# A recommender tower with pairwise products: product 68 moves from GpSimd to VectorE, which reads ScalarE's copy

### Which function is being tuned?

```python
e = jnp.stack([tbl_0[ids[:, 0]], ..., tbl_39[ids[:, 39]]], axis=1)      # 512 x 40 x 32
vi, vj = e[:, _I_IDX, :], e[:, _J_IDX, :]                               # all pairs i < j
z = jnp.einsum('bke,kef,bkf->bk', vi, W, vj)                            # 512 x 780
h = jnp.concatenate([z, dense_ctx], axis=1)                             # 512 x 796
h = jnp.maximum(h @ W_top1 + b_top1, 0.0)                               # 512
h = jnp.maximum(h @ W_top2 + b_top2, 0.0)                               # 256
y = h @ W_top3                                                          # 1
```

### Which lines change?

Operation 68 moves from `POOL_OPS` to `COPIED_OPS`, and `VECTOR_ORDER` has one "w" more, between those of products 67 and 69. ScalarE copies the same operations in the same order as before, since it copies those of both lists. TensorE's order and the banks are the same. What the semaphores count is worked out from the lists: `by_vector` is one more from 68 on, `by_pool` one less, and the sum over 68 and 69 has no GpSimd product any more.

```diff
 VECTOR_ORDER = ("pppppppppppppppppppwpppppwpwpwpwwpwwpwwwwwpwwwwpwwpwwpwwwwwwwwwwwwwwwwwwwwwwwwwwwwwwwwwwwwwwwwwwwwww"
-                "awwawwwawwwwwwwwawwwwwwawwaaawwwwww")
+                "awwwawwwawwwwwwwawwwwwwawwaaawwwwww")
...
-POOL_OPS = [68, 72, 78, 88, 92, 94]
-COPIED_OPS = [26, 28, 32, 34, 37, 39, 43, 47, 50, 52, 60, 62, 65, 67, 77, 90]
+POOL_OPS = [72, 78, 88, 92, 94]
+COPIED_OPS = [26, 28, 32, 34, 37, 39, 43, 47, 50, 52, 60, 62, 65, 67, 68, 77, 90]
```

More of the change, by code:

```diff
@@ L105 @@
 VECTOR_ORDER = ("pppppppppppppppppppwpppppwpwpwpwwpwwpwwwwwpwwwwpwwpwwpwwwwwwwwwwwwwwwwwwwwwwwwwwwwwwwwwwwwwwwwwwwwww"
-                "awwawwwawwwwwwwwawwwwwwawwaaawwwwww")
+                "awwwawwwawwwwwwwwawwwwwwawwaaawwwwww")
 SCALAR_ORDER = "IIIIIIoLoIILoLoooLooLooozLccccLzcc1cLcczc111cLcczccccLczccccz"
-POOL_OPS = [68, 72, 78, 88, 92, 94]
-COPIED_OPS = [26, 28, 32, 34, 37, 39, 43, 47, 50, 52, 60, 62, 65, 67, 77, 90]
+POOL_OPS = [72, 78, 88, 92, 94]
+COPIED_OPS = [26, 28, 32, 34, 37, 39, 43, 47, 50, 52, 60, 62, 65, 67, 68, 77, 90]
 SCALAR_ONE_HOTS = [8, 13, 19, 24, 26, 27, 28, 29, 31, 32, 35]
```

### What did one profiled run look like?

The page is one execution under the profiler, slowest core; times in us unless marked ns, Lnnn a source line. Parts: engine busy times, 40 slices in busy tenths (PEclk is TensorE's granted clock), DMA queues, the critical chain, the costliest instruction groups (busy, mean ns, idle before and its releaser), DMA issues.

```text
span 192.4 us, 3365 instructions
## 1 busy us (share of the span) xinstructions
PE 177.0 (92%) x1360; PEld 55.1 (29%) x1360; DVE 147.1 (76%) x141; ACT 91.1 (47%) x80; POOL 118.6 (62%) x106
## 2 busy tenths in 40 slices
PE   0799979994999999999999999999699999999994
PEld 0133333321333322322322223232122222223441
DVE  0779999887989978898789788987758868783500
ACT  3567999999899822443325405340132124210421
POOL 3877887787877877787777777887924022800000
PEclk9999999999999999999999999999999999999999
DMA  4999501000000187000000000000000000000000
GB/s 140 292 407 372 204 7 17 18 11 13 13 17 10 19 271 243 14 14 10 10 14 14 14 14 14 15 10 14 7 3 0 0 3 0 0 0 3 0 0 0
DMA packets 7191, 10.72 MB, mean 56 GB/s; under 512 B 2036, under 2 KB 4728, under 8 KB 7176
## 3 DMA queue, kind: packets, MB, share of 16 engines
q1 hardware_dynamic: 4104, 8.93, 13.0%
q0 software_dynamic: 3072, 1.58, 4.7%
HBM read 10.49 MB, written 0.00 MB: 55 GB/s over the span
## 4 chain that ended last, share of the span: by engine, by line
POOL 55%; PE 26%; issue 16%; DMA 1%; ACT 1%; DVE 0%; POOLq 0%; ACTq 0%
POOL rows L378 54%; PE z_ps L613 7%; PE ring_ps L596 7%; PE ring_ps L620 7%; PE ring_ps L656 4%; POOL prod L314 1%; DMA idx<-ids 1%; ACT copied L426 1%; ACT h L459 0%; PE ring_ps L583 0%; PE ring_ps L662 0%; DVE y_sb L523 0%; POOLq L314 0%; ACTq L425 0%
## 5 line engine op out<-in xcount | busy, mean ns | idle before, releaser
L378 POOL DMA_INDIRECT rows<-table,idx x96 | 104.2, 1085 | 31.4 <-issue 28.9
L314 DVE TENSOR_TENSOR prod<-ring_ps,emb 128x1024 f32<-128x1024 f32 x78 | 92.9, 1220 | 21.9 <-PE ring_ps L596 21.7
L596 PE MATMUL ring_ps<-emb,wall 32*128 32x512 f32 (+1 forms) x400 | 62.2, 639 | 4.2 <-DVE prod L314 1.5
L613 PE MATMUL z_ps<-prod,consts_sb 128*32 128x512 f32 x400 | 50.0, 600 | 1.6 <-POOL prod L314 1.6
L426 ACT ACTIVATE copied<-ring_ps 128x1024 f32<-128x1024 f32 x22 | 22.5, 1025 | 56.7 <-PE ring_ps L596 56.7
L596 PEld LDWEIGHTS ring_ps<-emb,wall 32*128 32x128 f32 (+1 forms) x400 | 17.2, 183 | 43.3 <-DVE prod L314 21.7
L620 PE MATMUL ring_ps<-zt,w_sb 128*128 128x512 f32 x56 | 27.2, 615 | 0.0
L314 POOL TENSOR_TENSOR prod<-copied,emb 128x1024 f32<-128x1024 f32 x6 | 14.1, 2366 | 18.6 <-ACT copied L426 18.5
L402 ACT ACTIVATE distance<-ids,vocab 128x2048 f16<-128x2048 f16 x11 | 22.0, 2000 | 3.3 <-PE ring_ps L570 2.7
L405 ACT ACTIVATE one_hot<-distance,vocab 128x2048 bf16<-128x2048 f16 x11 | 22.0, 2002 | 0.4
L481 DVE TENSOR_SCALAR one_hot<-ids,vocab 128x2048 bf16<-128x2048 f16 x25 | 18.3, 771 | 2.3 <-PE ring_ps L570 1.5
(11 more groups left out here) (25 smaller groups left out, 56.6 us busy)
## 6 DMA issues: line engine op xcount, KB each, us to landing
w_sb<-w SPq DMA_DIRECT2D x1, 1792.0 KB, 8.1
rows<-table,idx POOLq DMA_INDIRECT x96, 2.4
table<-hot_table SPq DMA_DIRECT2D x2, 640.0 KB, 5.0
table<-hot_table SPq DMA_DIRECT2D x2, 512.0 KB, 4.2
wall<-w_pairs SPq DMA_DIRECT2D x1, 640.0 KB, 9.8
wall<-w_pairs SPq DMA_DIRECT2D x1, 576.0 KB
wall<-w_pairs SPq DMA_DIRECT2D x1, 512.0 KB, 8.3
w_sb<-w SPq DMA_DIRECT2D x1, 512.0 KB, 9.2
```

Source lines behind the costliest of these rows:

```text
L314: return eng.tensor_tensor(prod[:, o % RING_P], products, emb[:, slots:slots + 1, :].to_broadcast([P, 2, BATCH]), ALU.mult)
L378: nc.gpsimd.indirect_dma_start(rows[:, k, c, r, :], None, tables[f], bass.IndirectOffsetOnAxis(ap=idx[:, c, f:f + 1], axis=0)).then_inc(ga ...
L596: mm = nc.tensor.matmul(pair(("map", g), i // 2)[:, i % 2, :], wall[own, g, :], emb[own, stream, :], start=True, stop=True)
L613: mm = nc.tensor.matmul(z_ps[DIM * g:DIM * (g + 1), :], sel[:, m, :], prod[:, t // 2 % RING_P, t % 2, :], start=m == 0, stop=last)
```

### How long did it take before?

| | before |
|---|---|
| median of 3 runs | 195.17 us (194.7 to 195.27) |
| time of the profiled execution | 194.21 us |
| span of the profiled execution | 192.4 us |
| TensorE matmuls busy | 177.0 us (92%) |
| VectorE busy | 147.1 us (76%) |
| ScalarE busy | 91.1 us (47%) |
| GpSimd busy | 118.6 us (62%) |
| granted TensorE clock | 1.00 |

### What was predicted before the run?

Up to 138.69 us the end was taken as set by GpSimd's gathers and product 68, then TensorE. Removing 1.64 us and adding 0.61 gave -1.03, so 195.17 - 1.03 = 194.14 us, range 193.2 to 195.1.

### Did it help?

Change in run time: -0.59%.

| | before | after |
|---|---|---|
| median of 20 runs each | 194.73 us (193.89 to 195.62) | 194.09 us (192.87 to 231.53) |
| time / span of the profiled execution | 194.21 / 192.4 us | 192.98 / 191.2 us |
| TensorE / VectorE busy | 177.0 / 147.1 us | 176.9 / 148.2 us |
| ScalarE / GpSimd busy | 91.1 / 118.6 us | 91.0 / 116.4 us |

The ratio after to before is 0.9941, 95% interval 0.9916 to 0.9967; the predicted time was 194.14. The ratio leaves out executions more than 1.5% above the fastest of their own kernel, which are five of the changed kernel at 195.8 to 196.3 us and two at 231 us, and none of before, so it flatters the change.

The account below looks back on a forecast made before the run.

Parts of the forecast that it names:

- The wait that goes: TensorE's stall before the sum over 68 to 71, waiting for GpSimd's product 68, is removed: 1.64 us.
- The new stall at the map of 72 and 73: TensorE waits there for VectorE's later product 70, whose bank it needs: 0.61 us, bounds 0.44 and 1.07.
- the two delays between engines: Copy's end to waiting product, 0.09 us, and product's end to waiting matmul, 0.07, both within the new stall.
- GpSimd's product 72: Takes 68's place behind the gathers, ends at 138.93 us; TensorE wants it at 140.58, so 1.65 of cover.
- The lock: The GpSimd gather begun during VectorE's product 68 from an SBUF copy lasts 0.38 us longer, covered, so no price.
- The rival in which the product waits for the gather: VectorE's product 68 stands until the running gather ends at 129.83; gain only 0.63 us, 194.54; chance 0.06.
- The sum at full clock: Kernel's end: removed wait plus new stall, -1.64 + 0.61 = -1.03 us, profiled span 192.4 to 191.4.
- I take the difference over to it: Applies the profiled execution's -1.03 us to the timed median before, 195.17, which is 0.96 above the profiled time.
- larger gain, because GpSimd is later: Rival: later gathers in timed runs make the removed stall 1.64 + 0.96 us; 193.18 us; chance 0.14.
- Slower: the removed wait isn't there, and the new one is: Rival: gathers end earlier in timed runs, only the new stall stays; pure loss of 0.61, 195.78 us; chance 0.07.
- break-even: In the slower rival, gain and loss cancel if the gathers end 1.03 us earlier, at 135.04.

Follow-up runs that it names:

- e2: Changed kernel with VectorE's add of layer 1 moved from in front of product 70 to behind it; ratio to before 0.9925.
- e3: Changed kernel, but VectorE multiplies product 68 straight from PSUM and ScalarE's copy of it is left out; ratio to before 0.9932.
- e12: Changed kernel plus six half-width matmuls of zero weights, three in each of TensorE's idle gaps near 43 and 46 us; median 193.66 us.
- e11: Kernel before plus six half-width matmuls of zero weights, three in each of TensorE's idle gaps near 43 and 46 us; median 194.44 us.
- e4: Kernel before with the last two of the 96 gathers left out, their rows loaded early by SyncE; 192.23 us at full clock, 195.36 at 0.98.
- e5: Changed kernel with the last two of the 96 gathers left out, their rows loaded early by SyncE; 193.35 us at full clock, 196.19 at 0.98.
- e10: Changed kernel with product 68 straight from PSUM, plus six half-width zero-weight matmuls in TensorE's two idle gaps; median 192.82 us, ratio to before 0.9908.
- e1: The changed kernel run again, nothing altered; ratio to before 0.9985 (0.9944 to 1.0026), 193.41 us at full clock.
- e7: Kernel before with the four transposes of turn 8 (near 117 us) done five times over; 194.64 us at full clock, 197.07 at 0.98.
- e8: Changed kernel with the four transposes of turn 8 done five times over; 195.16 us at full clock, 197.88 at 0.98.
- e9: Changed kernel with VectorE's add behind product 70, plus nine full-width zero-weight matmuls in TensorE's two idle gaps; 197.58 us.

### Why was the prediction right in its steps, and how its sum was put on the wrong base?

- **The wait that goes** (1.64 us): right. Gone in the profile after, and gone in every variant that frees GpSimd's queue.
- **The new stall at the map of 72 and 73** (0.61 us, bounds 0.44 and 1.07): right in place and cause, 0.72 measured from start to start. The 0.11 between them are the two delays between engines: copy 68 ended at 128.01 + 1.02 = 129.03 and product 68 began 0.14 later, not 0.09; product 70 ended at 132.04 + 1.23 = 133.27 and the map began 0.13 later, not 0.07. e2 and e3 each take most of the stall away by the link that the working named.
- **GpSimd's product 72**: forecast from 136.57 to 138.93, measured 136.31 to 138.70. With everything in this execution 0.3 us earlier, that is the forecast.
- **The lock**: forecast 0.38 more for the gather, measured 1.38 - 0.95 = 0.43, covered as forecast. The reading that a gather which begins inside of a product from a copy ends 0.81 behind it held in the new place (0.82), and e3 shows that a product from PSUM doesn't do it. The rival in which the product waits for the gather is out: product 68 began at 129.17, inside of the gather that ended at 129.52.
- **The sum at full clock**: the spans differ by 192.4 - 191.2 = 1.2. Of that, 0.31 is there ahead of the change (the map of 70 and 71 began at 130.07 before and at 129.76 after). In e12 and e11 the same step stands at 130.22 and 129.90, the other way round, so this is taken for scatter. The change itself makes 141.61 - 140.38 - 0.31 = 0.92, against 1.03: -1.64 + 0.72, so the whole difference is in the new stall's size.
- **The median**: 194.14 forecast, 194.09 measured, and here the working was wrong and the number holds by luck. The step that failed is "I take the difference over to it". The 0.96 us between the profiled execution and the median shown was taken for something that doesn't touch the sum, or, in a rival, for late gathers. By the times it was the fallen clock: the three shown, 195.17, 195.27 and 194.70, fit before's groups at 0.98 (195.14 to 195.81) and 0.99 (194.28 to 194.88), and none of the 27 at full clock is above 194.43; their own clocks aren't on record. The profiled 194.21 had 1.00. For an execution like these three the change doesn't give -1.03 but +0.4 to +0.9. The measured median came out near the forecast because ten of the changed kernel's 20 executions had the full clock: it is the middle between the tenth, 193.36, and the eleventh, 194.81, a time that no execution had.
- **The rivals**: "larger gain, because GpSimd is later" had the sign of the 0.96 backwards: TensorE was later, not GpSimd. "Slower: the removed wait isn't there, and the new one is" was given 0.07 and describes, by their clock and time, 42 of 69 executions of before. Its mechanism and its price (0.61; 0.72 in the profile, 0.4 to 0.9 by the times) are right, and so is its break-even as a distance between the two engines, but the text looked only at gathers that end earlier.

Weighed by before's own mix of 27 to 42 (the changed kernel's was 13 to 17, and the two at 0.77) at some -1.0 and +0.7, the change is worth about (27 x -1.0 + 42 x 0.7) / 69 = 0.0 us: nothing. With the gaps filled it is worth 0.8 by the medians.

What stays open: why an execution's clock falls at the two gaps in one run and not in the next; whether the two of 231 us (clock 0.77) have the same origin, since neither was profiled; what makes e11's three executions at 0.998 so fast; and the excess of the change's cost in e4 and e5 at full clock.

### What carries over to other kernels?

A stall between two engines is a difference of two arrival times, so before its removal is booked, ask for each of the two what moves it from execution to execution, and look at the granted clock of every time that the sum is put on, not of the profiled one alone. Taking an operation off a late engine puts it on another's queue: walk that queue until its lateness is absorbed or meets a bank, as here at product 70, and order the queue so that what TensorE waits for comes first (e2). Where TensorE has idle gaps in which its clock falls, matmuls that add nothing and fit the gaps can be worth more than the schedule around them: here 0.8 us of the median on top of e3 (193.58 to e10's 192.82), and a spread of 0.8 in place of 3.5 us.

### What did the runs show of the hardware?

- TensorE's clock fell to its lower level for some 3 to 7 us at the second of two idle gaps of 1.30 and 1.49 us, in each of the seven profiles with a mean clock of 0.98 to 0.99 (e1 to e5, e7, e8); 42 of 69 executions of the kernel before had such a mean, and 0 of 31 with the gaps filled. A mean clock of 0.98 costs the changed kernel some 3 us (span 194.5 against 191.2), and the kernel before, whose end at full clock is set by GpSimd's queue, only 1.2 in its time.
- A gather's issue on GpSimd (0.94 us) that begins while VectorE multiplies two SBUF operands ends 0.81 to 0.83 us behind that product (12 of the 14 such products in before's profile), and takes up to 1.90 us in all. VectorE was not held in turn: product 68 began inside of a gather and took 1.22, and the longest such product took 1.28.
- Of fp32 matmuls with 128 x 32 weights and 512 columns, those of e9, which all write the same 32 partitions of `z_ps`, take 0.89 us each; the four of a step of the sum, which write four different groups of 32, take 1.0 us together (140.38 to 141.38 after). The expectation of e9 had overlooked it.
